# Three edits to a two-layer AdaLN kernel: order of one projection stage, contexts of the linear attention, and the number format of the routing

**Trace summary.** The page is one execution under the profiler, slowest core; times in us unless marked ns, Lnnn a source line. Parts: engine busy times, 40 slices in busy tenths (PEclk is TensorE's granted clock), DMA queues, the critical chain, the costliest instruction groups (busy, mean ns, idle before and its releaser), DMA issues. The chain is left out here.

```text
span 2737.7 us, 35743 instructions
## 1 busy us (share of the span) xinstructions
PE 2324.2 (85%) x12274; PEld 1206.8 (44%) x12274; DVE 1888.4 (69%) x4438; ACT 1560.1 (57%) x2086; POOL 484.4 (18%) x475
## 2 busy tenths in 40 slices
PE   5968799999947747999999999999999999678886
PEld 2667756666624423333333333333333333245554
DVE  3557623333336748888888888888888886389896
ACT  2324111111124424888888888888888888555552
POOL 0023211111154210000000000000000000177775
PEclk8965589999978866999999999999999999899998
DMA  7633111111144361313323332332332330177776
GB/s 233 214 88 99 56 39 46 45 45 47 46 116 137 125 133 27 57 36 61 62 45 48 61 54 39 61 57 36 61 61 39 54 61 25 63 221 224 248 225 178
DMA packets 127228, 244.46 MB, mean 89 GB/s; under 512 B 29991, under 2 KB 70439, under 8 KB 120651
## 3 DMA queue, kind: packets, MB, share of 16 engines
q1 hardware_dynamic: 89770, 147.78, 24.2%
q0 software_dynamic: 27056, 85.09, 10.6%
q10 hardware_dynamic: 10224, 9.31, 1.0%
HBM read 187.67 MB, written 53.37 MB: 88 GB/s over the span
## 5 line engine op out<-in xcount | busy, mean ns | idle before, releaser
L1620 DVE TENSOR_REDUCE t_peak<-t_mx_ps 128x2 f32<-128x1024 f32 (+1 forms) x896 | 936.6, 1069 | 198.7 <-PE t_mx_ps L1717 188.4
L1680 ACT ACTIVATE t_p<-t_sT_ps 128x1024 f32<-128x1024 f32 x1024 | 991.5, 1022 | 128.9 <-PE t_sT_ps L1742 128.8
L1717 PE MATMUL t_mx_ps<-t_k,t_q 48*128 48x512 f32 x1792 | 503.9, 442 | 87.4 <-DVE t_peak L1620 87.4
L1753 PE MATMUL t_pv_ps<-t_p,t_v 128*32 128x512 f32 x4096 | 546.4, 605 | 0.7 <-ACT t_p L1680 0.6
L1742 PE MATMUL t_sT_ps<-t_q,t_k 50*128 50x512 f32 x2048 | 485.3, 440 | 15.2 <-DMA t_q<-t_negT 11.0
L1742 PEld LDWEIGHTS t_sT_ps<-t_q,t_k 50*128 50x128 f32 x2048 | 205.2, 185 | 351.9 <-ACT t_p L1680 281.4
L1717 PEld LDWEIGHTS t_mx_ps<-t_k,t_q 48*128 48x128 f32 x1792 | 221.0, 190 | 303.7 <-DVE t_peak L1620 233.6
L1917 POOL DMA_INDIRECT p_Y<-in_L_table_dram,p_sl x256 | 258.2, 1009 | 225.6 <-DVE p_sl L2002 149.1
L1591 POOL COPY t_v<-v 128x256 f32<-128x256 f32 x32 | 12.7, 400 | 1213.6 <-PE t_pv_ps L1753 1213.6
L1055 DVE TENSOR_TENSOR e_fuse<-e_u_ps,e_silu 128x512 f32<-128x512 f32 x71 | 49.1, 692 | 204.1 <-PE e_u_ps L989 204.1
L1688 ACT ACTIVATE t_gain<-t_sT_ps 128x1024 f32<-128x1024 f32 x128 | 131.1, 1024 | 102.0 <-PE t_sT_ps L1717 102.0
(11 more groups left out here) (227 smaller groups left out, 2729.1 us busy)
## 6 DMA issues: line engine op xcount, KB each, us to landing
t_q<-qk_dram SPq DMA_DIRECT2D x192, 128.0 KB, 4.9
t_k<-qk_dram SPq DMA_DIRECT2D x192, 128.0 KB, 7.8
qk_dram<-c_parts SPq DMA_DIRECT2D x32, 512.0 KB, 4.1
ys_dram<-e_y ACTq DMA_DIRECT2D x71, 128.0 KB, 1.7
od_dram<-t_o SPq DMA_DIRECT2D x128, 64.0 KB
od<-od_dram SPq DMA_DIRECT2D x16, 512.0 KB, 5.7
t_kd<-kd_dram SPq DMA_DIRECT2D x192, 32.0 KB, 7.9
x_res<-in_L_attn_x_dram SPq DMA_DIRECT2D x1, 4096.0 KB, 20.7
```

Source lines behind the costliest of these rows:

```text
L1620: nc.vector.reduce_max(peak[:, w, at:at + count], mx_ps[:, 0:2, :] if count == 2 else mx_ps[:, 2:3, :], AX.X).then_inc(mx_read, 1)
L1680: nc.scalar.activation(probs[:, kt % 2, hf * 1024:(hf + 1) * 1024].rearrange("p (j n) -> p j n", n=512), sT_ps[:, slot], ACT.Exp).then_inc ...
L1717: return nc.tensor.matmul(to, q[half:half + ROWS, u, m * P:(m + 1) * P], keys[half:half + ROWS, u], start=True, stop=True)
L1753: mm = nc.tensor.matmul(pv_ps[j * VW:(j + 1) * VW, :], v[:, u, kt, :], probs[:, kt % 2, j * 512:(j + 1) * 512], start=(kt == 0), stop=(kt ...
```

**Old kernel.**

| what | us |
|---|---|
| time, median of 3 (lowest, highest) | 2735.09 (2734.47, 2736.35) |
| profiled execution: time, span | 2739.56, 2737.7 |
| stage that applies the linear attention | about 147 to 289 |
| routing stage | about 289 to 345 |
| of it, TensorE's token sums (128 matmuls) | 317.07 to 344.66 |
| projection stage | about 792 to 991 |
| context matmuls of one group (first group) | 160.05 to 167.08 |
| normalised scaling of the first and the last group starts | 187.7, 279.7 |
| granted TensorE clock in 147 to 287, in 287 to 345, in 830 to 1000 | 0.52, 0.50, 0.85 of full speed |

**Reference program.**

```python
# layer 0, linear attention on h = layernorm(x) * (1 + ca) + sa
q, k = relu(h @ Wq.T + bq), relu(h @ Wk.T + bk)          # 16 heads of 16
kv = einsum('bnhd,bnhp->bhdp', k, v); k_sum = k.sum(axis=1)
denom = maximum(einsum('bnhd,bhd->bnh', q, k_sum), 1e-6)
ctx = einsum('bnhd,bhdp->bnhp', q, kv)
x = x + ga * (layernorm(ctx / denom + h) * gamma + beta)
# layer 0, experts: top 2 of 8 by a router on h2
h2 = layernorm(x) * (1 + cb) + sb
probs = softmax(h2 @ router)                              # which experts, which weights
# layer 1, attention: projections of the normalised residual
h = layernorm(x) * (1 + ca) + sa
qkv = h @ Wqkv                                            # then rope, softmax attention
```

**Change tried.** In the apply stage the context matmul takes the context and the denominator columns (136 columns) in one matmul; the denominators are inverted a group earlier on VectorE; `y` has two buffers; the last addition of the feed-forward input (`h2`) goes to GpSimd; ScalarE's copy of the transposed input (`turned`) comes one group later, as do the routing matmuls on TensorE; VectorE reads a group's logits before it scales the next. Constants of the routing stage are loaded at the start of the apply stage, and the one-hot tiles are float32r. In the projection ScalarE's deviation and normalisation follow the third pair of copies of a group and no longer the second.

```diff
@@ stage_linear_attention_apply, SyncE @@
+                for m, n in ((k.tri, "tri"), (k.ones, "ones"), (k.rank, "rank"), (k.start, "tile_start"), (k.iota, "iota"), (k.ids, "ids")):
+                    sp.dma_start(m[:], io[n]).then_inc(k.route_in, 16)
                 sp.dma_start(mask[:], io["head_mask"]).then_inc(w_in, 16)
@@ GpSimd @@
+                def shift_in(g):
+                    pool.wait_ge(scaled, g + 1)
+                    pool.wait_ge(h2_out, 16 * (g + 1))
+                    pool.wait_ge(hT_done, g + 1)
+                    by = k.mods[:, g // GB:g // GB + 1, SB, :].to_broadcast([P, G, D])
+                    nc.gpsimd.tensor_tensor(h2[:], xn[:, 1], by, ALU.add).then_inc(h2_ready, 1)
                 base(0)
-                for g in range(0, NG - 1):
-                    add_h(g)
-                    base(g + 1)
-                add_h(NG - 1)
+                add_h(0)
+                for g in range(NG):
+                    if g + 1 < NG:
+                        base(g + 1)
+                        add_h(g + 1)
+                        shift_in(g)
@@ VectorE @@
+                def denominators(g):
                     dve.wait_ge(ctx_done, g + 2)
...
                 def group(g):
-                    residual(g)
                     if ahead:
                         attended(g + 1)
+                    residual(g)
                     x_statistics(g)
+                    if g + 2 < NG:
+                        denominators(g + 2)
+                    deviation(ox, 1, g)
                     if ahead:
                         y_statistics(g + 1)
-                    deviation(ox, 1, g)
+                    if g >= 1:
+                        logits(g - 1)
+                    scale(g)
                     if ahead:
                         deviation(oy, 0, g + 1)
-                    if not (isinstance(g, int) and g == 0):
-                        logits(g - 1)
-                    ffn_input(g)
+                    else:
+                        last_shift(g)
@@ ScalarE @@
                 def group(g):
                     deviation(1, g)
+                    normalise(1, g, lambda s: k.x[:, g * G + s, :])
+                    if g >= 1:
+                        turned(g - 1)
                     if ahead:
                         deviation(0, g + 1)
-                    normalise(1, g, ...)
-                    if ahead:
-                        normalise(0, g + 1, lambda s: y[:, s, :])
-                    act.wait_ge(hT_done, g + 2)
-                    nc.scalar.copy(h2T[:], hT_ps[:]).then_inc(hT_ready, 1)
+                        normalise(0, g + 1, lambda s: y[:, (g + 1) % 2, s, :])
@@ TensorE @@
-                            nc.tensor.matmul(ctx_ps[:, s, c * P:(c + 1) * P], q, kvd[:, ..., c, 0:P], ...)
-                            mm = nc.tensor.matmul(ctx_ps[:, s, D + c * HC:D + (c + 1) * HC], q, kvd[:, ..., c, P:], ...)
+                            mm = nc.tensor.matmul(ctx_ps[:, s, c * KVW:(c + 1) * KVW], qT[:, c, s * P:(s + 1) * P],
+                                                  kvd[:, g // GB, c, :], start=True, stop=True, skip_group_check=True)
...
-                for g in range(0, NG - 2):
-                    context(g + 2)
-                    route(g)
-                route(NG - 2)
+                for g in range(NG):
+                    if g + 2 < NG:
+                        context(g + 2)
+                    if g >= 1:
+                        route(g - 1)
                 route(NG - 1)
@@ stage_route @@
-        at_place = sb("r_at_place", [P, 4, G, P])
+        at_place = ctx.enter_context(nc.sbuf_tensor("r_at_place", [P, 4, G, P], F32R))
+        at_id = ctx.enter_context(nc.sbuf_tensor("r_at_id", [P, 4, G, k.COLS], F32R))
...
-                            mm = nc.tensor.matmul(token_ps[:, 0:k.COLS], at_place[:, 2 * u + c, s, :], at_tile[:, 2 * u + c, s, :],
+                            mm = nc.tensor.matmul(token_ps[:, 0:k.COLS], at_place[:, 2 * u + c, s, :], at_id[:, 2 * u + c, s, :],
@@ stage_project, ScalarE @@
                     copies(g, 1)
+                    copies(g, 2)
                     if ahead:
                         deviation(g + 1)
                         normalise(g + 1)
-                    copies(g, 2)
                     copies(g, 3)
```

More of the change, by code:

```diff
@@ L458, in stage_linear_attention_apply @@
         mask = sb("b_mask", [P, P + HC])
-        kvd = sb("b_kvd", [P, B, DC, P + HC])
+        KVW = P + HC
+        kvd = sb("b_kvd", [P, B, DC, KVW])
         router = sb("b_router", [P, DC, E])
@@ L465, in stage_linear_attention_apply @@
         rden = sb("b_rden", [P, G, H])
-        y = sb("b_y", [P, G, D])
+        y = sb("b_y", [P, 2, G, D])
         stats = sb("b_stats", [P, 2, G, 6])
@@ L484, in stage_linear_attention_apply @@
         hT_done, hT_ready, lg_done, lg_read = sem("b_hT"), sem("b_hTr"), sem("b_lg"), sem("b_lgr")
+        scaled = sem("b_scaled")
         with nc.Block() as block:
@@ L514, in _ @@
                 sp.wait_ge(k.w_moe_in, 48 * E)
+                sp.wait_ge(k.route_in, 96)
                 sp.wait_ge(h2_out, 16 * (NG + 1))
@@ L527, in add_h @@
                 def add_h(g):
-                    pool.wait_ge(ctx_read, g + 1)
-                    wait_alone(pool, h_in, 16 * (g + 1))
-                    nc.gpsimd.tensor_tensor(y[:], y[:], h[:], ALU.add).then_inc(h_used, 1)
-                base(0)
-                for g in range(0, NG - 1):
-                    add_h(g)
-                    base(g + 1)
-                add_h(NG - 1)
+                    pool.wait_ge(ctx_read, DC * (g + 1))
+                    pool.wait_ge(h_in, 16 * (g + 1))
+                    nc.gpsimd.tensor_tensor(y[:, g % 2], y[:, g % 2], h[:], ALU.add).then_inc(h_used, 1)
+                def shift_in(g):
[4 more added lines that the diff above has]
+                    nc.gpsimd.tensor_tensor(h2[:], xn[:, 1], by, ALU.add).then_inc(h2_ready, 1)
+                base(0)
+                add_h(0)
[4 more added lines that the diff above has]
+                        shift_in(g)
             @block.vector
@@ L548, in _ @@
                 nc.vector.tensor_tensor(beta[:], beta[:], k.mods[:, :, GA, :], ALU.mult).then_inc(beta_ready, 1)
-                Y_STEPS, X_STEPS = 2 + G + 1, 2 + G + 1 + 1
                 def statistics(o, w, src):
@@ L564, in deviation @@
                     nc.vector.scalar_tensor_tensor(shift[:, w], mv[:, w, :, 0], -1.0, std[:, w], ALU.mult, ALU.mult).then_inc(rstd_ready[w], 1)
-                def attended(g):
-                    oy.turn(g, 0, Y_STEPS)
+                def denominators(g):
                     dve.wait_ge(ctx_done, g + 2)
-                    den = ctx_ps[:, :, D:D + H]
-                    oy.mark(nc.vector.tensor_scalar_max(rden[:], den, DENOM_EPS))
+                    both = ctx_ps[:, :, 0:DC * KVW].rearrange("p s (c w) -> p s c w", w=KVW)
+                    oy.mark(nc.vector.tensor_scalar_max(rden[:].rearrange("p s (c h) -> p s c h", h=HC), both[:, :, :, P:], DENOM_EPS))
@@ L572, in attended @@
                     oy.settle()
                     oy.mark(nc.vector.reciprocal(rden[:], rden[:]))
+                def attended(g):
                     oy.settle()
-                    nc.vector.tensor_tensor(y[:].rearrange("p s (h d) -> p s h d", d=DH),
-                                            ctx_ps[:, :, 0:D].rearrange("p s (h d) -> p s h d", d=DH),
-                                            rden[:].unsqueeze(3).to_broadcast([P, G, H, DH]), ALU.mult).then_inc(ctx_read, 1)
+                    if g >= 2:
+                        dve.wait_ge(xn_ready[0], (g - 1) * G)
+                    for c in range(DC):
+                        nc.vector.tensor_tensor(y[:, g % 2, :, c * P:(c + 1) * P].rearrange("p s (h d) -> p s h d", d=DH),
+                                                ctx_ps[:, :, c * KVW:c * KVW + P].rearrange("p s (h d) -> p s h d", d=DH),
+                                                rden[:, :, c * HC:(c + 1) * HC].unsqueeze(3).to_broadcast([P, G, HC, DH]), ALU.mult).then_inc(ctx_read, 1)
@@ L579, in y_statistics @@
                 def y_statistics(g):
-                    wait_alone(dve, h_used, g + 2)
-                    statistics(oy, 0, lambda s: y[:, s, :])
+                    dve.wait_ge(h_used, g + 2)
+                    statistics(oy, 0, lambda s: y[:, g % 2, s, :])
                 def residual(g):
-                    ox.turn(g, B, X_STEPS)
                     dve.wait_ge(xn_ready[0], (g + 1) * G)
-                    ox.mark(nc.vector.tensor_tensor(xn[:, 0], xn[:, 0], gamma[:, bass.ds(g // GB, 1), :].to_broadcast([P, G, D]), ALU.mult))
+                    ox.mark(nc.vector.tensor_tensor(xn[:, 0], xn[:, 0], gamma[:, g // GB:g // GB + 1, :].to_broadcast([P, G, D]), ALU.mult))
@@ L589, in residual @@
                     ox.settle()
                     dve.wait_ge(x_based, g + 1)
-                    xg = k.x[:, bass.ds(g * G, G), :]
```

(76 more changed lines are left out.)

**Estimate beforehand.** The prediction took the three stages to be bound by chains of waits, not by a full engine. Its terms, apply +52, routing -7 and projection -26, summed to +19 us, near 2755 us, range 2737 to 2775, with 0.82 for slower.

**Outcome.** The kernel needs nearly the same time, 0.2% less.

The changed kernel takes 2731.92 us in the median (2725.51 to 2736.38, 12 runs), the kernel before 2736.85 us (2729.84 to 2741.76, 12 runs). The ratio is 0.998, with a 95% interval of 0.997 to 0.9989: 4.9 us faster, where 19 us slower was forecast. The profiled execution took 2736.38 us, its span is 2734.6 us.

What follows compares the result with a forecast made beforehand.

Steps and rivals of the forecast that it cites:

- +52 for the apply stage: Apply stage: five groups cost 42 us more, group 6 2.6, the last group 7, the start 1; about +52.
- -7 for the routing: Routing: most of the 4.1 us constants wait goes, token sums become paced by VectorE's 1.5 us per half group; -7 us.
- -26 for the projection: Projection: third copies no longer stand behind ScalarE's normalisation, gaining about 3.5 us in each of seven groups; -26 us.
- uncapped 4.3 us: Projection: with the order swapped, the transposes end 4.3 us earlier, before the limit by gathers is applied.
- gather limit: Projection: gathers of expert rows, landing about 3 us before ScalarE used them, limit the gain to about 3.5 us a group.
- a ring of waits: Apply stage: GpSimd addition, store, query load, contexts, normalisation, copy, logits and scaling follow one another; 22.3 us, 8.5 more, five groups.
- The group after them: Apply stage, group 6: no context to wait for, but copy and logits stay in line; about 16.4 us, 2.6 more.
- the query load behind the store: Apply stage: SyncE queues queries of group g+2 behind the store of group g-1, whose input comes from GpSimd; load 5 us.
- The strongest way to the other side: Early query load: group 16.7 us, apply adds about 25, projection gives 30, routing 8; 2722 us. Faster by over 0.2%: 0.11.

**Why the prediction was wrong.**

**The outcome and its cause.** The change is worth 4.9 us of 2737 (ratio 0.998, 0.997 to 0.9989) because a gain of 37 us in the projection and one of 8 in the routing stand against a loss of 46 in the apply stage. Runs show the two sides: the projection edit alone takes 2700.55 us against 2737.51, the other edits without it 2769.48. The split between apply and routing is read from the profiles, as no run has the routing edits alone. The forecast was 2755 us, 19 slower, out of +52 for the apply stage, -7 for the routing and -26 for the projection.

**The projection, the step that failed.** The forecast saw ScalarE's copies of the group's third tile standing behind the normalisation and put the gain at 4.3 us a group, then cut it to 3.5 because the gathers of expert rows were said to land only about 3 us before ScalarE uses them. They do not limit anything: the rows have two buffers, and a gather issued in one group is for the mixing after the next one. In the changed kernel the issues of one group's gathers run from 863.5 to 874.2 us and land about 3 us later each; the mixing at 874.90 reads the other buffer, filled earlier, and the new rows are first read at 892.70. With that edit alone in the kernel before, the groups ran at 17.8 us, where a gather limit was to hold them at 19.3 or more. The gain was 5.3 us in each of seven groups on average, 36.8 in the profile, where 26 was written down. That term alone is 11 of the 24 us of error.

Not even the forecast's uncapped 4.3 us would have been enough. TensorE's granted clock rose too: before, four matmuls after 4.98 us of idleness took 3.62 us, at a mean granted clock of 0.54 in 868.5 to 872.2 us, near the lower of its two levels (1.2 GHz); just before that idleness, in 860 to 862, it was 1.00 (2.4 GHz). In the changed kernel the same four follow on without a gap, at 1.00, and take 1.88. The forecast left such a gain out; no run separates how much of the 5.3 comes from the order alone and how much from the clock.

**The apply stage: right in sign, the mechanism half seen, 5.5 us too much, and the total near by luck.** The forecast described a ring of waits with a period of 22.3 us for five groups; the trace shows that ring, at 20.5. It is shorter in the context matmuls (3.9 for 4.9 us), in the small steps around the denominators (1.1 for 1.3) and in the store, its issue and the load (5.2 for 5.5). So the five groups cost 33.6 us more and not 42. The group after them, which was to take 16.4 us as it has no context to wait for, took 19.7, and this gave 3.5 us of the surplus back.

Of the growth of a group from 13.8 to 20.5 us, the main cause is the wait for the logits. Their copy on ScalarE and their matmuls come later than before, while VectorE still reads them ahead of the scaling: 4.95 us of waiting, where there was none. With the logits read one group later the kernel took 2702.16 us, 29.8 less, and a group 16.0. The forecast also held the query load behind the store responsible, and said that without it a group would take 16.7. With the load put first the kernel took 2730.08 us, only 1.8 less, and a group 19.9; the group without a context still took 19.7.

What the forecast had not seen is that VectorE and GpSimd hold each other up: an operation of 0.16 us lasts 2.31 and the residual addition 3.25 for 1.22, 4.2 us a group. With the load first and two of GpSimd's additions cut to 8 of 256 channels the residual addition was 1.22 again, a group took 17.8 us, and the apply stage 13.6 us less. So two chains of nearly equal length stood side by side, and the forecast knew one of them. The strongest way to the other side, named as 16.7 us a group and 2722 us, did not happen: the time came out under the forecast mainly through the projection.

The trace agrees here with the Trainium skill, page "SBUF — State Buffer", section "Who interferes with whom", which says that a VectorE instruction with two inputs in this memory contends with a GpSimd instruction that reads it, and that the port pair that the two share is an exclusive lock. The stretched operations have two such inputs and end with GpSimd's addition or one own duration after it. VectorE's division, which reads one input from PSUM, keeps its length beside such an addition (two in 1.28 us for 1.29), and so do the layer norm's statistics (bn_stats), with one input (0.41 us each).

**The routing: right in mechanism, 1.4 us short.** -7 forecast, -8.4 in the profile: the wait for constants fell from 4.10 to 0.32 us, and the token sums, paced by VectorE and GpSimd at 1.46 us a step and no longer by TensorE at 1.7, took 22.5 us for 27.6.

**The sum.** The measured stage terms give 46.5 - 8.4 - 36.8 = +1.3 us. The remaining -4.4 us of the span are in stages that no edit touches (2.0 before the apply stage, 1.1 in the experts, 1.3 in the attention and after). The attention and last stages alone differ by up to 9 us between profiles of kernels in which their code is the same, so these 4.4 us can't be credited to the change, and why they vary is open. With the projection right and the other two terms as forecast the sum would have been near +8. The stages that were edited come out even to within what the profiles can tell; the small gain that the twelve runs show has no stage to its name.

**What to carry to other kernels.**

Before a long wait is said to limit a gain, count the buffers and follow one transfer to the instruction that reads it: the use that comes next in time may belong to an older transfer. When a reordering delays the making of a result, look at who still reads it, and where: if that read stands just before the reader's own critical step, everything that makes the result joins the ring. Moving one 0.2 us read a group later was worth 30 us here. And a net of large opposing terms needs a range as wide as the terms' own errors: here two of the three were mis-sized, by 5.5 and 11 us.

**What the runs showed of the hardware.**

A small VectorE operation can take as long as the GpSimd addition beside it: 128x4 elements with two inputs in on-chip memory lasted 2.31 us for 0.16, and 1.22 us became 3.25. The reverse was seen too: GpSimd's addition lasted 3.32 us for 2.35 when it began just after VectorE's multiplication of 1.23 (210.73 and 210.63 us). The 1.23 us addition moved from VectorE to GpSimd thus took 2.34 us there, and held VectorE up for 2.15.

The 64 token matmuls of the program leave 64 matmul records in float32r and left 128 in float32. Four of the program's take 1.07 us; before, 16 sets of four ran without a break in 27.6 us, 1.7 a set. The granted clock was 0.50 (1.2 GHz) in both profiles, and a load of the weights lasted 0.33 us in both.

Four projection matmuls (128x512) took 1.88 us at a granted clock of 1.00, and 3.62 at a mean of 0.54 after TensorE had been idle for 4.98 us.
